# Every third C product of a selective scan goes to ScalarE and accumulating DMAs

## The edit

Of the 64 turned tiles of a chunk, 20 (units 0, 3, 6 to 57) are multiplied by their column of C on ScalarE, into scaled_h in SBUF. Two such tiles make a half. The first two halves of a chunk are stored to a DRAM buffer by DMAs that ScalarE issues, the other eight are added to it there by accumulating DMAs that GpSimd issues, and two more accumulating DMAs add the buffer to xs at the end. Before each DMA that GpSimd issues stands a small multiplication of 128 by 4 elements. VectorE sums the other 44 tiles as before; the statistics that follow wait for the last two DMAs.

The gate is multiplied in place, so its own buffer is gone, and ScalarE's next gate waits for the addition on GpSimd. B is loaded row by row into three places, 512 loads instead of 256. The projection is read from PSUM by one activation instead of two, and the two matrix products that use it take all its rows. ORDER and some places of the timetable are moved.

```diff
-BG = 2
...
+SCALE_LATER = 5
+EVERY = 3
+SCALED = 20
+HALVES = SCALED // 2
+def on_scalar(unit):
+    return unit % EVERY == 0 and unit < EVERY * SCALED
+def vector_units(unit):
+    return sum(not on_scalar(u) for u in range(unit))
+def half_of(unit):
+    return unit // (2 * EVERY)
+def place_of(t):
+    return (0, t // 3) if t in (0, 3) else (1, t - 1)
+def tiles_of(pair):
+    return slice(0, 4, 3) if pair == 0 else slice(1, 3)
-ORDER = (some("K1", 0, 3) + some("R1", 0, 0, 1, 2, 3)
-         + some("T2", 2, 0) + some("V1", 0, 0) + some("T2", 2, 1) + some("V1", 0, 1) + some("T2", 2, 2)
+ORDER = (some("K1", 0, 2, 3) + some("R1", 0, 0, 1, 2, 3)
+         + some("V1", 0, 0) + some("T2", 2, 0) + some("V1", 0, 1) + some("T2", 2, 1) + some("T2", 2, 2)
          + some("V1", 0, 2) + some("T2", 2, 3) + some("V1", 0, 3)
          + some("K2", 2, 0, 1, 2, 3)
          + some("R2", 2, 0) + some("Z", 0, 0, 1, 2, 3) + some("R2", 2, 1) + some("P", 0, 0) + some("R2", 2, 2)
...
-         + some("K1", -1, 0, 1, 2))
+         + some("K1", -1, 0, 1))
...
-ACT_STEPS = {"T": 2, "Z": 1, "K": 3, "R": 1, "V": 0, "P": 2, "C": 1, "D": 2}
+ACT_STEPS = {"T": 2, "Z": 1, "K": 3, "R": 1, "V": 0, "P": 1, "C": 1, "D": 2}
...
-STATS_SLOT = 6
+STATS_SLOT = 7
...
+    for q in range(2, HALVES):
+        give_pool(PHASES + EVERY * (2 * q + 1) + SCALE_LATER + 1, "Y", q)
+    for pair in range(2):
+        give_pool(2 * PHASES + SUM_LATER - 1, "F", pair)
+    for kind, at in (("2", 2 * PHASES + SUM_LATER + 3), ("Z", read_at["V1", TT - 1] + 1), ("1", -PHASES + 4 * STATS_SLOT)):
         for s in range(2 * TT + 1 if kind == "1" else TT + 1):
...
-        gated = sb("gated", [P, 2, D])
...
+        proj = sb("proj", [PROJ + 1, T])
...
-        b_all = sb("b_all", [P, 2, BG, T])
+        b_all = sb("b_all", [P, 3, T])
...
+        scaled_h = sb("scaled_h", [P, 2, 2, D])
+        paced = sb("paced", [P, HALVES, DG])
+        column_sum = nc.dram_tensor("column_sum", (2, 2, P, 2, D), F32, kind="Internal").ap()
...
+        def tile_read(it, j, unit):
+            if on_scalar(unit):
+                return scaled, count(it, scaled, SCALED * j + unit // EVERY + 1)
+            return summed_through(it, j, unit)
+        def b_place(n):
+            return n % 2 if n else 2
+        def half_landed(it, j, q):
+            pair, turn = q % 2, q // 2
+            if turn == 0:
+                return half_stored[pair], count(it, half_stored[pair], 16 * (j + 1))
+            return half_added[pair], count(it, half_added[pair], 16 * ((HALVES // 2 - 1) * j + turn))
...
+            def load_b(j, n):
+                row = scratch[j % 2, n:n + 1, :].broadcast_to([P, T])
+                sp.dma_start(b_all[:, b_place(n)], row).then_inc(b_in[b_place(n)], 16)
...
+                    for n in range(2, 12):
+                        sp.wait_ge(dbx_ready, count(it, dbx_ready, N * (it.i - 1) + n - 1))
+                        load_b(it.i - 1, n)
                 if it.has(0):
                     j = it.i
                     sp.wait_ge(*read_through(it, j, "P", 0))
-                    sp.dma_start(scratch[j % 2, 0:N // 2], bc_t[0:N // 2, :]).then_inc(scratch_in, 16)
-                    if (at := count(it, dbx_ready, N * j - BG)) is not None:
-                        sp.wait_ge(dbx_ready, at)
-                    sp.dma_start(scratch[j % 2, N // 2:N], bc_t[N // 2:N, :]).then_inc(scratch_in, 16)
+                    sp.dma_start(scratch[j % 2, 0:N // 2], proj[RANK:RANK + N // 2, :]).then_inc(scratch_in, 16)
+                    sp.dma_start(scratch[j % 2, N // 2:N], proj[RANK + N // 2:RANK + N, :]).then_inc(scratch_in, 16)
+                if it.has(1):
+                    for n in range(12, N):
+                        sp.wait_ge(dbx_ready, count(it, dbx_ready, N * (it.i - 1) + n - 1))
+                        load_b(it.i - 1, n)
+                if it.has(0):
...
-                pool.tensor_tensor(xs[:, j % RING, t], xs[:, j % RING, t], gated[:, t % 2], ALU.add).then_inc(
+                pool.tensor_tensor(xs[:, j % RING, t], xs[:, j % RING, t], gate[:, t], ALU.add).then_inc(
...
+                landed = b_in[b_place(n)]
+                uses, before = (1, 0) if n == 0 else (N // 2, n // 2) if n % 2 else (N // 2 - 1, n // 2 - 1)
+                pool.wait_ge(landed, count(it, landed, 16 * (uses * j + before + 1)))
+                b_n = b_all[:, b_place(n)].unsqueeze(1).broadcast_to([P, DG, T])
                 pool.tensor_tensor(dbx[:, n % 2], u[:], b_n, ALU.mult).then_inc(dbx_ready, 1)
+            def add_half(it, j, q):
+                pair = q % 2
+                pool.wait_ge(scaled, count(it, scaled, SCALED * j + 2 * q + 2))
+                pool.wait_ge(*half_landed(it, j, q - 2))
+                pool.tensor_tensor(paced[:, q - 2], ones[:], ones[:], ALU.mult)
+                pool.dma_start(column_sum[j % 2, pair], scaled_h[:, pair], accum_op=ALU.add).then_inc(
+                    half_added[pair], 16)
+            def add_sum(it, j, pair):
+                if pair == 0:
+                    pool.wait_ge(*summed_through(it, j, N * TT - 1))
+                pool.wait_ge(*half_landed(it, j, HALVES - 2 + pair))
+                pool.tensor_tensor(paced[:, HALVES - 2 + pair], ones[:], ones[:], ALU.mult)
+                pool.dma_start(xs[:, j % RING, tiles_of(pair)], column_sum[j % 2, pair],
+                               accum_op=ALU.add).then_inc(sum_added, 16)
...
+                    if what == "C" and j >= 2:
+                        act.wait_ge(*summed_through(it, j - 2, N * TT - 1))
+                        act.wait_ge(*tile_read(it, j - 2, EVERY * (SCALED - 1)))
+                    if what == "R" and ffn_number(KIND[piece[1]], j) > 0:
+                        act.wait_ge(x_added, count(it, x_added, TT * (ffn_number(KIND[piece[1]], j) - 1) + k + 1))
...
-                elif what == "P" and step == 0:
-                    act.activation(dt_r[0:RANK, :], src[0:RANK], ACT.Identity, bias=b_x[0:RANK])
                 elif what == "P":
-                    act.activation(bc_t[:], src[RANK:PROJ], ACT.Identity, bias=b_x[RANK:PROJ]).then_inc(free, 1)
+                    act.activation(proj[0:PROJ], src[0:PROJ], ACT.Identity, bias=b_x[:]).then_inc(free, 1)
                 elif what == "C":
...
+            def scale_column(it, j, unit):
+                m, t, q = unit // TT, unit % TT, half_of(unit)
+                pair, slot = place_of(t)
+                if unit == 0:
+                    act.wait_ge(*read_through(it, j, "C", 0))
+                if unit % (2 * EVERY) == 0 and (q >= 2 or j > 0):
+                    act.wait_ge(*half_landed(it, *((j, q - 2) if q >= 2 else (j - 1, HALVES - 2 + q))))
+                act.wait_ge(h_turned, count(it, h_turned, N * TT * j + unit + 1))
+                act.activation(scaled_h[:, pair, slot], h_tok[:, unit % 2], ACT.Copy,
+                               scale=bc_tok[:, j % 2, t, N + m:N + m + 1]).then_inc(scaled, 1)
+            def begin_sum(it, j, q):
+                act.wait_ge(scaled, count(it, scaled, SCALED * j + 2 * q + 2))
+                if j >= 2:
+                    act.wait_ge(sum_added, count(it, sum_added, 32 * (j - 1)))
+                act.dma_start(column_sum[j % 2, q], scaled_h[:, q]).then_inc(half_stored[q], 16)
             def body(it):
                 for phase in range(PHASES):
                     if phase + AHEAD < PHASES and it.has(1):
                         decay(it, it.i - 1, phase + AHEAD)
                     if phase + AHEAD >= PHASES and it.has(0):
                         decay(it, it.i, phase + AHEAD - PHASES)
+                    unit = phase - SCALE_LATER
+                    if unit >= 0 and on_scalar(unit) and it.has(1):
+                        scale_column(it, it.i - 1, unit)
+                    for q in range(2):
+                        if unit == EVERY * (2 * q + 1) + 1 and it.has(1):
+                            begin_sum(it, it.i - 1, q)
...
-                if (at := count(it, summed, N * TT * j + unit - TT + 1)) is not None:
-                    dve.wait_ge(summed, at)
+                before = [u for u in range(t, unit, TT) if not on_scalar(u)]
+                if before:
+                    dve.wait_ge(*summed_through(it, j, before[-1]))
...
-                    dve.wait_ge(summed, count(it, summed, N * TT * (j + 1)))
+                    dve.wait_ge(sum_added, count(it, sum_added, 32 * (j + 1)))
...
-                if (at := count(it, x_added, TT * ffn_number(KIND[which], j) + k - 1)) is not None:
-                    dve.wait_ge(x_added, at)
-                dve.scalar_tensor_tensor(out=gated[:, k % 2], in0=gate[:, k], scalar=1.0, in1=ring[:, b],
+                dve.scalar_tensor_tensor(out=gate[:, k], in0=gate[:, k], scalar=1.0, in1=ring[:, b],
...
-                    if phase >= SUM_LATER and it.has(1):
-                        sum_column(it, it.i - 1, phase - SUM_LATER)
-                    if phase < SUM_LATER and it.has(2):
```

(68 more changed lines are left out.)

## The program it belongs to

```python
x = x + 0.5 * ffn(layernorm(x))      # ffn: sigmoid(xr @ W_r.T) * (square(relu(xk @ W_k.T)) @ W_v.T)
x = x + attn(layernorm(x))
x = x + 0.5 * ffn(layernorm(x))

def attn(x):                         # the scan, written as a loop over the tokens l
    dt_r, B, C = split(x @ x_proj_w.T + x_proj_b, [64, 80], axis=-1)
    dt = softplus(dt_r @ dt_proj_w.T + dt_proj_b)
    h[l, d, n] = exp(dt[l, d] * A[d, n]) * h[l - 1, d, n] + dt[l, d] * x[l, d] * B[l, n]
    return einsum('bldn,bln->bld', h, C)
```

## Baseline

| what | value |
|---|---|
| median of the timed runs | 4668.8 us (4665.96 to 4671.12) |
| the profiled execution, time | 4670.36 us |
| the profiled execution, span from first to last instruction | 4668.5 us |
| VectorE (DVE) busy | 4407.6 us, 94% of the span |
| TensorE (PE) busy | 4039.4 us, 87% |
| GpSimd (POOL) busy | 3515.3 us, 75% |
| ScalarE (ACT) busy | 3148.8 us, 67% |
| DMA queue of SyncE, share of 16 engines | 12.7% |
| mean granted TensorE clock | 0.964 |

### One profiled run, no edit

The page is one execution under the profiler, slowest core; times in us unless marked ns, Lnnn a source line. Parts: engine busy times, 40 slices in busy tenths (PEclk is TensorE's granted clock), DMA queues, the critical chain, the costliest instruction groups (busy, mean ns, idle before and its releaser), DMA issues. The chain is left out here.

```text
span 4668.5 us, 62952 instructions
## 1 busy us (share of the span) xinstructions
PE 4039.4 (87%) x17664; PEld 2495.9 (53%) x17664; DVE 4407.6 (94%) x5441; ACT 3148.8 (67%) x5475; POOL 3515.3 (75%) x2188
## 2 busy tenths in 40 slices
PE   5788988988998889988888888988988988988967
PEld 2455555545555555555555555555555555555544
DVE  0899999999999999999999999999999999999995
ACT  4666777766777666767666777666777666777652
POOL 2777887777887777877787877777877777877773
PEclk9799999999999999999999999999999999999978
DMA  1011111111110111110111110111110111110110
GB/s 64 31 41 46 51 51 34 45 50 47 51 51 30 49 46 50 51 51 28 50 47 50 51 46 33 50 46 51 51 46 33 51 47 51 51 47 32 41 41 23
DMA packets 73417, 210.50 MB, mean 45 GB/s; under 512 B 6274, under 2 KB 6530, under 8 KB 72643
## 3 DMA queue, kind: packets, MB, share of 16 engines
q1 hardware_dynamic: 73026, 205.98, 12.7%
HBM read 171.35 MB, written 34.60 MB: 44 GB/s over the span
## 5 line engine op out<-in xcount | busy, mean ns | idle before, releaser
L473 POOL TENSOR_TENSOR dbx<-u,b_all 128x2048 f32<-128x2048 f32 x512 | 2333.9, 4558 | 1.4 <-issue 1.2
L510 ACT ACTIVATE dec<-dt,neg_a 128x512 f32<-128x512 f32 x2048 | 1414.1, 691 | 1201.3 <-DVE h L670 1160.2
L670 DVE TENSOR_TENSOR_SCAN h<-dec,state,dbx 128x512 f32<-128x512 f32 x1536 | 1955.6, 1273 | 25.8 <-POOL state L457 15.2
L768 PEld LDWEIGHTS h_tok<-eye,h 128*128 128x128 f32 x8192 | 1013.5, 144 | 1387.5 <-issue 1104.7
L768 PE MATMUL h_tok<-eye,h 128*128 128x128 f32 x8192 | 1294.3, 282 | 452.2 <-DVE h L670 365.3
L686 DVE SCALAR_TENSOR_TENSOR xs<-h_tok,bc_tok,xs 128x512 f32<-128x512 f32 x2048 | 1491.5, 728 | 53.8 <-PE h_tok L768 52.8
L818 PE MATMUL ring<-mixed,w_k 128*128 128x512 f32 x2048 | 1008.5, 607 | 39.4 <-DVE mixed L717 39.4
L818 PE MATMUL ring<-w_r,mixed 128*128 128x512 f32 x2048 | 995.0, 595 | 0.0
L670 DVE TENSOR_TENSOR_SCAN h<-dec,dbx 128x512 f32<-128x512 f32 x512 | 620.8, 1213 | 14.3 <-ACT dec L510 14.3
L431 POOL TENSOR_TENSOR xs<-xs,gated 128x512 f32<-128x512 f32 x256 | 327.3, 1284 | 331.7 <-DVE gated L731 328.2
L818 PEld LDWEIGHTS ring<-mixed,w_k 128*128 128x128 f32 x2048 | 354.5, 197 | 264.4 <-issue 252.1
(11 more groups left out here) (60 smaller groups left out, 3206.8 us busy)
## 6 DMA issues: line engine op xcount, KB each, us to landing
b_all<-scratch_b SPq DMA_DIRECT2D x256, 512.0 KB, 3.6
xs<-in_x SPq DMA_DIRECT2D x32, 1024.0 KB, 5.4
out_y<-xs SPq DMA_DIRECT2D x32, 1024.0 KB, 5.2
w_k<-in_wk_t SPq DMA_DIRECT2D x1, 1024.0 KB
w_r<-in_wr_t SPq DMA_DIRECT2D x1, 1024.0 KB
h<-in_wv_t SPq DMA_DIRECT2D x1, 1024.0 KB
scratch_b<-bc_t SPq DMA_DIRECT2D x64, 16.0 KB
w_x<-in_xp_t SPq DMA_DIRECT2D x1, 192.0 KB
```

The lines of the kernel that those rows point to most:

```text
L473: pool.tensor_tensor(dbx[:, n % 2], u[:], b_n, ALU.mult).then_inc(dbx_ready, 1)
L510: act.activation(dec[:, unit % 2], dt[:, j % 2, g], ACT.Exp, scale=neg_a[:, g, n:n + 1]).then_inc(dec_ready, 1)
L670: dve.tensor_tensor_scan(h[:, n % 2, g], dec[:, unit % 2], dbx[:, n % 2, g], 0.0 if j % PER_BATCH == 0 else state[:, n, g:g + 1], ALU.mult ...
L768: ins = pe.transpose(h_tok[:, unit % 2, g * P:(g + 1) * P], h[:, m % 2, g, t * P:(t + 1) * P], eye[:])
```

## Forecast, written ahead of the run

The prediction took VectorE to bound the kernel, with three engines near 126 us after the change, and expected 137 us per step: 32 times 137 plus 40 is 4424 us. It predicted 4420 us, between 4290 and 4570.

## On the chip

New time over old: 1.044, so slower.

| what | before | after |
|---|---|---|
| median of the timed runs | 4669.96 us (4 runs) | 4876.0 us (4871.96 to 4877.14, 4 runs) |
| ratio to before | | 1.044, 95% interval 1.0422 to 1.0458 |
| span of the profiled execution | 4668.5 us | 4874.1 us |
| mean granted TensorE clock | 0.964 | 0.961 |

What follows compares the result with a forecast made beforehand.

Steps and rivals of the forecast that it cites:

- The loads that it added up: Forecast busy time per step after the change: VectorE 126.7 us, TensorE 126.6, GpSimd near 125, ScalarE about 112.
- VectorE bounds the kernel, and 20 sums of 0.728 us come off it: VectorE, busy 141.3 us per step, was taken as the limit; losing 20 column sums saves 14.6 us, leaving 126.7.
- A step takes 144.65 us, start and end 40: Profile rows of 289.3 us were taken as two steps; thirty-two steps make 4629 us, with some 40 us of start and end.
- Each stretch is as long as its fullest engine, five of eight shrink by 1.9 us, and the step by 7.6 to 137: Across a step's stretches, five shrink to VectorE's or TensorE's time, three cannot; after some loss to waiting, 137 us is expected.
- ScalarE's two full stretches: Two stretches with ScalarE busy 16.4 and 17.3 of 18 us; 1.9 us of scalings each make about 18.3 and 19.2.
- GpSimd's ten issues take 1.2 us each: Each DMA issue on GpSimd, priced by no row, was taken as 1.2 us, between nothing and 3.6; GpSimd stands near 125.
- The rival that was named, 3.6 us for an issue: Each issue holds GpSimd 3.6 us, its step becomes 149 us and the time about 4810; slower overall had chance 0.09.
- The wait for the last accumulation takes some of it back: Waiting for the last accumulating DMA was to take back some of the five stretches' shrinkage; no separate size was given.

## Looking back

### Why the prediction was wrong

It forecast 4420 us, a gain of some 250, and the kernel became 206 us slower. The loads that it added up came out nearly as forecast. Busy times of the page over 32 steps are 126.5 us a step for VectorE (126.7 forecast), 128.3 for TensorE (126.6), 120.2 for GpSimd (125) and 107.7 for ScalarE (112); for VectorE that was luck in part, as both terms of its difference (141.3 - 14.6) were about 3 us too high. But the step took 147.3 us and not 137. What failed is the step from the loads to the time, which put the waits between the engines at almost nothing.

The main cause has two halves. VectorE was not alone at the limit: with the 20 sums taken away and nothing put in their place the kernel went only from 4793.4 to 4640.4 us in the new order of TensorE's work, and from 4669.4 to 4490.9 in the old, so there were at most 153 to 178 us to win. And the scalings and DMAs that take the sums' place cost 236 us (4640.4 to 4876.0), while VectorE's own work grew by 18 us: the rest is waits. The clock does not explain it: the mean granted TensorE clock was 0.964 before and 0.961 after.

Measured one after another, each against the one before it: rows of B, gate in place and one projection -11 us (4669.4 to 4658.4); the new order +135 (4793.4); 20 sums off VectorE -153 (4640.4); scalings on ScalarE +103 (4743.7); stores, issues and accumulations +132 (4876.0). The split between the order and the DMAs depends on this sequence: the whole change in the old order took 4870.6 us, so with the scalings and DMAs in place the new order costs only 5 us, and in the old order the scalings and DMAs cost more.

- *VectorE bounds the kernel, and 20 sums of 0.728 us come off it.* VectorE was 94% busy, but that alone did not make it the limit, and the price of a sum was too high. The mean of a group counts the tail in which an instruction overlaps the next. In the timeline of before (start us, us, engine, line) a sum lasts 0.72 us, and the scan behind it starts 0.64 us later:

```profile
2009.77 0.72 DVE L686 SCALAR_TENSOR_TENSOR xs<-h_tok,bc_tok,xs 128x512 f32<-128x512 f32 x1
...
2010.41 1.27 DVE L670 TENSOR_TENSOR_SCAN h<-dec,state,dbx 128x512 f32<-128x512 f32 x1
```

  With the sums left out and nothing put in, VectorE's busy time fell by 388 us in the new order (4418.2 to 4030.3) and by 380 in the old (4407.6 to 4027.3), 0.61 and 0.59 us for each of the 640 sums, about 12 us a step and not 14.6. The Trainium skill, page "Perfetto Trace Analysis", section "Optimizing Scalar/DVE Operations", says that part of a profiled instruction's time, the acknowledgement of its write, overlaps with the next; this trace agrees.

- *A step takes 144.65 us, start and end 40.* The rows cover 289.3 us, which was taken for two steps. The starts of the scans give 140.4 us a step (means over 24 steps), so start and end are about 175 us (4668.5 - 32 x 140.4). By itself this moves the forecast little.

- *Each stretch is as long as its fullest engine, five of eight shrink by 1.9 us, and the step by 7.6 to 137.* This is the step that failed first. With the sums left out, a step shrinks by 4.4 us in the new order and by 5.2 in the old. Nearly all of that lies in states 0 to 6 of the 16 that the scan of a chunk runs through (4.1 and 5.2 us); states 7 to 12 gain nothing (+0.3 and +0.1). The idea of a next limit was right, but it was read from busy shares over 18 us, while VectorE is held up piece by piece. Its waits in the new order (us in total, times, longest), with all sums:

```profile
DVE h L770 <- POOL dbx L527: 125.8, 33, 10.4
...
DVE h L770 <- ACT dec L586: 46.9, 120, 0.8
DVE xs L787 <- PE h_tok L869: 25.9, 57, 1.0
```

  and with the 20 left out:

```profile
DVE h L768 <- POOL dbx L527: 185.2, 62, 10.4
DVE xs L785 <- PE h_tok L869: 126.6, 232, 1.8
DVE h L768 <- ACT dec L586: 107.2, 163, 1.4
```

  The waits for TensorE's turned tiles and ScalarE's decay lie mostly in states 7 to 12, those for dbx, the scan's input that GpSimd forms, at the seam of two chunks. These three grew by 220 us, and so took back most of the 388 us that VectorE saved.

- *ScalarE's two full stretches grow from 18.1 and 18.0 us to 18.3 and 19.2.* There the size was about right: states 8 to 11, where they lie, take 31.3 us with all sums on VectorE in the new order and 32.7 in the changed kernel. What is wrong is that the stretches beside them were to shrink: over states 7 to 12 the scalings cost 3.0 us a step. ScalarE's scaling has a fixed place in its order, and TensorE may not turn the tile after next until it is done. With scalings alone TensorE waited 249.7 us for them, and the kernel lost 103 us against the one that leaves the columns out.

- *GpSimd's ten issues take 1.2 us each.* They take less. Their rows last 0.95 us (256 that add halves) and 1.41 us (64 that add the sum to xs), but where GpSimd has work waiting, the next instruction starts 0.63 and 0.71 us after the issue's start (means of 219 and 63 issues of the changed kernel), as here (GpSimd, start us, us):

```profile
2019.00 0.83 POOL L539 DMA_DIRECT2D column_sum<-scaled_h  x1
2019.61 5.20 POOL L512 TENSOR_TENSOR u<-dt,z_t 128x512 f32<-128x512 f32 x4
```

  GpSimd's busy time grew by 10.3 us a step where 14 were forecast. The rival that was named, 3.6 us for an issue, is not what happened. The DMAs cost by what waits for them: with DMAs of zeros and no scalings the kernel took 4759.4 us, 119 more than with neither, and VectorE's wait for their landing was 75.2 us of that.

- *The wait for the last accumulation takes some of it back.* It got no size of its own. It is 88.5 us, 2.8 us in each step, and that only because the statistics and the FFN behind them had been moved later; with the old order put back in the whole change it is 260.3 us.

- *The new order.* It was shown in the diff and given no price. With all sums on VectorE it costs 135 us; in the whole change it costs 5 us, since it also hides 172 us of the landing. It moves a quarter of the product with W_k of the first FFN from the end of a step to the start of the next, and with it all that follows to a later place. The logarithms start during the last of state 13's four scans instead of the second. From there GpSimd has a queue of fixed length to the first dbx of the next chunk: dt, dbx of state 15, additions, u, dbx. In the kernel with the new order and all sums on VectorE it reads (GpSimd, start us, us)

```profile
1976.25 5.04 POOL L492 TENSOR_TENSOR dt<-dt,relu 128x512 f32<-128x512 f32 x4 [3.44 <-ACT dt L708]
...
1982.62 4.54 POOL L527 TENSOR_TENSOR dbx<-u,b_all 128x2048 f32<-128x2048 f32 x1
1987.10 2.52 POOL L485 TENSOR_TENSOR xs<-xs,gate 128x512 f32<-128x512 f32 x2
1989.56 4.98 POOL L508 TENSOR_TENSOR u<-dt,z_t 128x512 f32<-128x512 f32 x4
...
1994.70 4.52 POOL L527 TENSOR_TENSOR dbx<-u,b_all 128x2048 f32<-128x2048 f32 x1
```

  and VectorE, two pieces further on than it was before, meets its end:

```profile
1999.35 1.28 DVE L770 TENSOR_TENSOR_SCAN h<-dec,state,dbx 128x512 f32<-128x512 f32 x1 [4.24 <-POOL dbx L527]
```

  In the kernel before the same queue took as long, and VectorE waited 0.70 us there:

```profile
1926.56 4.99 POOL L438 TENSOR_TENSOR dt<-dt,relu 128x512 f32<-128x512 f32 x4 [1.78 <-ACT dt L632]
...
1944.98 4.55 POOL L473 TENSOR_TENSOR dbx<-u,b_all 128x2048 f32<-128x2048 f32 x1
```

```profile
1949.66 1.28 DVE L670 TENSOR_TENSOR_SCAN h<-dec,state,dbx 128x512 f32<-128x512 f32 x1 [0.70 <-POOL dbx L473]
```

  From dt's start to that scan it is 23.1 us in both. VectorE's wait for dbx is 125.8 us in the new order and 8.8 us in the old one, 117 of the 135 us. That this queue is the cause of all 135 us is read from the waits and not shown: with three additions put behind that dbx the kernel took 4789.1 instead of 4793.4 us, and with a row of B loaded earlier besides 4752.2. Together they gave back 41 us, and part of the wait turned up at the second dbx. How to take the rest away stays open.

### What to carry to other kernels

An engine that is 94% busy in a fixed timetable need not be the one to relieve: leave its work out once, before paying for a way to move it; here that showed 153 us to win out of 388 us of busy time, and 178 out of 380 in the old order. Price a reorder like any other part of a change, by what it does to the longest in-order queue across the seam of two iterations. Then price what comes in the place of that work by who will wait for it, and not by its busy time alone: the loads here were forecast within 5% and the time was not. Take an instruction's price from the distance of starts, not from the mean duration of a group.

### What the runs showed of the hardware

- An accumulating DMA of 512 KB landed 5.9 us after its issue (SBUF added into DRAM) and 6.7 us (DRAM added into SBUF), where the plain store of the same tiles to the same buffer took 3.5 us. The Trainium skill, page "DMA: Bandwidth & Descriptors", section "Anatomy of one DMA — SWDGE (gpsimd) path", fits such a DMA of GpSimd by 2.0 us plus the bytes at 436 GB/s, an estimate of 3.2 us here; the plain store, which ScalarE issued, is near that, and the accumulating ones are well above. How much of the difference is the accumulation and how much the other issuer, no run here separates.
- The row of such a DMA on GpSimd is its issue, not its transfer:

```profile
L539 POOL DMA_DIRECT2D column_sum<-scaled_h x256 | 243.1, 950 | 0.0
...
L548 POOL DMA_DIRECT2D xs<-column_sum x64 | 77.4, 1409 | 0.0
```

  0.95 us against the landing's 5.9. The page "Perfetto Trace Analysis" of the Trainium skill, section "DMA Instruction — SWDGE (GPSIMD)", says that this time ends with the writing of the descriptors; the rows agree.
- Instructions behind such an issue look longer, but those whose starts can be compared take no more time. GpSimd's copy of the state has a mean of 424 ns instead of 201, and key_low 1538 instead of 1277. But two key_low and the start of the copy behind them are 2.46 us apart after issues as before (GpSimd, start us, us; the changed kernel first):

```profile
2043.64 3.43 POOL L502 TENSOR_TENSOR key_low<-relu,key_high 128x512 fp32r<-128x512 f32 x2
2046.10 1.12 POOL L515 TENSOR_TENSOR state<-h,ones 128x4 f32<-128x4 f32 x1
```

```profile
1949.48 2.52 POOL L444 TENSOR_TENSOR key_low<-relu,key_high 128x512 fp32r<-128x512 f32 x2
1951.94 0.22 POOL L457 TENSOR_TENSOR state<-h,ones 128x4 f32<-128x4 f32 x1
```

  Where the next instruction follows at once, the mean from start to start of key_low is 1.23 us in both kernels.
